# Output products of sixteen latent experts: 64 instead of 128 columns, token halves in different columns of the array

## What was changed

Each of the two output products of an expert takes 64 columns of weights instead of 128 and writes 64 partitions: half 0 of the tokens partitions 0 to 63 of bank 6, half 1 partitions 64 to 127 of bank 7. The two are issued one behind the other, after the front of an odd item. ScalarE copies 64 partitions without the factor, and the product with `lat_up` takes the 64 rows that its half of the tokens has. The order at the end of the stage changes accordingly.

```diff
--- before.py
+++ after.py
@@ -689,9 +689,13 @@
 
 
             x, par = j % 2, j // 2
-            pe.wait_ge(s_weighted, n + 1)
-            nc.tensor.matmul(bank[6 + x][:, :], B0["expert"][:, par, 2 * HID:2 * HID + 2 * LAT], G0["prod"][:, j % RING, :],
-                             start=False, stop=last, skip_group_check=True).then_inc(s_back, 1)
+            pe.wait_ge(s_weighted, n + 2 - x)
+            nc.tensor.matmul(bank[6 + x][LAT * x:LAT * (x + 1), :], B0["expert"][:, par, 2 * HID + LAT * x:2 * HID + LAT * (x + 1)],
+                             G0["prod"][:, j % RING, :], start=False, stop=last, skip_group_check=True).then_inc(s_back, 1)
+
+        def back_pair(pe, n, j, last=False):
+            back_product(pe, n, j, last)
+            back_product(pe, n + 1, j + 1, last)
 
         def mix0_logits():
             nc.tensor.wait_ge(s_m0_w, 1)
@@ -760,10 +764,10 @@
                         for x in range(2):
                             nc.tensor.matmul(bank[6 + x][:, :], zeros_bf[:, 0:P], zeros_bf[:, 0:SEQ],
                                              start=True, stop=False, skip_group_check=True)
-                    if j >= BACK_LAG:
-                        back_product(pe, n - BACK_LAG, j - BACK_LAG)
-                    elif not first:
-                        back_product(pe, n - BACK_LAG, j - BACK_LAG + BLOCK)
+                    if j % 2 and j >= BACK_LAG:
+                        back_pair(pe, n - BACK_LAG, j - BACK_LAG)
+                    elif j % 2 and not first:
+                        back_pair(pe, n - BACK_LAG, j - BACK_LAG + BLOCK)
 
             def shared_out(r):
                 nc.tensor.matmul(bank[r][:, :], zeros_bf[:, 0:P], zeros_bf[:, 0:SEQ], start=True, stop=False,
@@ -777,20 +781,18 @@
             pe.wait_ge(s_prod, 2)
             mix0_blocks(pe, block_of)
             last = 2 * E0 - 1
-            back_product(pe, last - 2, BLOCK - 3)
             pe.wait_ge(s_weighted, last)
             shared_out(0)
             shared_out(2)
-            back_product(pe, last - 1, BLOCK - 2, last=True)
-            pe.wait_ge(s_weighted, last + 1)
+            back_pair(pe, last - 1, BLOCK - 2, last=True)
             shared_out(1)
             shared_out(3)
-            back_product(pe, last, BLOCK - 1, last=True)
             for t in range(NT):
                 if t % 4 == 0:
                     pe.wait_ge(s_acc, t // 4 + 1)
-                mm = nc.tensor.matmul(bank[t // 2][:, (t % 2) * D:(t % 2 + 1) * D], N0["acc"][:, t * P:(t + 1) * P],
-                                      B0["lat_up"], start=False, stop=True, skip_group_check=True)
+                rows = slice(LAT * (t // 4), LAT * (t // 4 + 1))
+                mm = nc.tensor.matmul(bank[t // 2][:, (t % 2) * D:(t % 2 + 1) * D], N0["acc"][rows, t * P:(t + 1) * P],
+                                      B0["lat_up"][rows, :], start=False, stop=True, skip_group_check=True)
                 if t % 2:
                     mm.then_inc(s_out0, 1)
 
@@ -829,8 +831,8 @@
             mix0_blocks(act, block_of)
             for x in range(2):
                 act.wait_ge(s_back, 2 * E0 - 1 + x)
-                nc.scalar.activation(N0["acc"][:, x * SEQ:(x + 1) * SEQ], bank[6 + x][:, :],
-                                     ACT.Identity, scale=0.5).then_inc(s_acc, 1)
+                rows = slice(LAT * x, LAT * (x + 1))
+                nc.scalar.activation(N0["acc"][rows, x * SEQ:(x + 1) * SEQ], bank[6 + x][rows, :], ACT.Identity).then_inc(s_acc, 1)
 
         route0_steps = [0]
```

## The program it belongs to

```python
x2 = x.reshape(-1, d)
shared = x2 @ sw1.T * _sqrelu(x2 @ swg.T) @ sw2.T
xl = x2 @ Wdown.T                                  # 1024 x 64
...
acc = jnp.zeros_like(xl)
for e in range(E):                                 # 16
    ye = xl @ rw1[e].T * _sqrelu(xl @ rwg[e].T) @ rw2[e].T
    acc = acc + w_dense[:, e:e + 1] * ye           # 1024 x 64
out = shared + acc @ Wup.T
```

## Baseline

| | |
|---|---|
| time, median of 3 runs | 726.75 us (722.49 to 730.27) |
| the profiled execution: its time, its span | 730.62 us, 728.7 us |
| TensorE matmul busy over the span | 690.4 us (95%) |
| VectorE, ScalarE, GpSimd busy | 462.1, 377.6, 336.2 us |
| granted clock of TensorE, whole span | 0.974 |
| output products of the experts | first starts at 399.7 us, last at 456.8 us, 64 records of 592 ns |

### Its profile

The page is one execution under the profiler, slowest core; times in us unless marked ns, Lnnn a source line. Parts: engine busy times, 40 slices in busy tenths (PEclk is TensorE's granted clock), DMA queues, the critical chain, the costliest instruction groups (busy, mean ns, idle before and its releaser), DMA issues.

```text
span 728.7 us, 12610 instructions
## 1 busy us (share of the span) xinstructions
PE 690.4 (95%) x3785; PEld 530.6 (73%) x3788; DVE 462.1 (63%) x1143; ACT 377.6 (52%) x778; POOL 336.2 (46%) x410
## 2 busy tenths in 40 slices
PE   3889999999999999999999999998999999999996
PEld 2678888988889888888977666875443345877775
DVE  6467667675775766667365787786687985233333
ACT  2456556464665646556154665277576775222221
POOL 4665582265733566254233347295200000577774
PEclk9999999999999999999899999997799999999999
DMA  6100110010100300000006563034443202123331
GB/s 220 52 16 30 30 45 15 1 41 20 58 0 0 109 2 0 0 0 0 1 4 207 176 205 96 1 61 73 81 70 51 40 23 77 52 87 104 102 94 58
DMA packets 24100, 41.99 MB, mean 58 GB/s; under 512 B 5976, under 2 KB 12888, under 8 KB 24048
## 3 DMA queue, kind: packets, MB, share of 16 engines
q1 hardware_dynamic: 24048, 41.41, 20.7%
HBM read 33.89 MB, written 1.15 MB: 48 GB/s over the span
## 4 chain that ended last, share of the span: by engine, by line
PE 53%; issue 17%; POOL 15%; DVE 7%; ACT 4%; DMA 1%; POOLq 1%; SPq 1%; DVEq 0%; ACTq 0%
PE bank L341 7%; PE bank L1372 4%; PE bank L693 4%; POOL farena L508 4%; PE bank L1352 3%; PE bank L1748 3%; POOL rarena L1681 3%; PE bank L1792 2%; PE bank L1089 2%; DVE farena L1475 2%; PE bank L685 2%; PE bank L303 2%; PE bank L686 2%; DVE bank L415 2%; PE bank L1340 2%
## 5 line engine op out<-in xcount | busy, mean ns | idle before, releaser
L508 POOL TENSOR_TENSOR farena<-farena,small 128x128 f32<-128x128 f32 (+3 forms) x128 | 91.4, 720 | 173.6 <-DVE small L436 171.2
L370 ACT ACTIVATE farena<-bank,small 128x128 f32<-128x128 f32 (+3 forms) x128 | 67.6, 528 | 109.2 <-DVE small L415 108.4
L1475 DVE TENSOR_REDUCE farena<-bank 128x1 f32<-128x512 f32 x128 | 80.3, 685 | 16.0 <-PE bank L1352 15.6
L341 PE MATMUL bank<-xnT_hi,rarena 128*128 128x512 f32 x256 | 83.1, 407 | 1.5 <-DVE xnT_lo L125 1.4
L1446 ACT ACTIVATE farena<-bank 128x1024 f32<-128x1024 f32 x64 | 63.3, 1022 | 26.4 <-PE bank L1340 25.9
L363 ACT ACTIVATE rarena<-bank 128x512 fp32r<-128x512 f32 (+3 forms) x128 | 55.7, 435 | 39.2 <-PE bank L303 38.8
L422 DVE TENSOR_TENSOR rarena<-bank,rarena 128x512 fp32r<-128x512 f32 (+3 forms) x128 | 62.4, 487 | 4.9 <-ACT rarena L363 4.4
L415 DVE CUSTOM_DVE_ANT_0 bank<-bank,mask 128x128 f32<-128x128 f32 (+3 forms) x128 | 63.0, 492 | 1.8 <-PE bank L319 1.1
L447 DVE SCALAR_TENSOR_TENSOR rarena<-bank,small,rarena 128x512 fp32r<-128x512 f32 x64 | 47.7, 745 | 20.8 <-ACT rarena L393 20.8
L303 PE MATMUL bank<-ident,farena 128*128 128x128 f32 x320 | 57.1, 277 | 0.0
L1895 DVE TENSOR_TENSOR farena<-bank,farena 128x512 f32<-128x512 f32 x22 | 15.2, 692 | 65.9 <-PE bank L1748 65.9
(11 more groups left out here) (212 smaller groups left out, 1818.7 us busy)
## 6 DMA issues: line engine op xcount, KB each, us to landing
rarena<-routed SPq DMA_DIRECT2D x20, 512.0 KB, 4.0
rarena<-rarena SPq DMA_DIRECT2D x96, 64.0 KB, 2.3
farena<-in_m_chunk SPq DMA_DIRECT2D x33, 128.0 KB, 2.1
farena<-in_w_qk SPq DMA_DIRECT2D x16, 256.0 KB, 2.6
farena<-in_m_expert SPq DMA_DIRECT2D x16, 192.0 KB, 2.6
farena<-in_w_v SPq DMA_DIRECT2D x4, 512.0 KB, 3.4
farena<-in_w_o SPq DMA_DIRECT2D x4, 512.0 KB, 3.3
X<-in_x SPq DMA_DIRECT2D x2, 512.0 KB, 4.5
```

The costliest lines, as they stand in the source:

```text
L341: mm = nc.tensor.matmul(out, lhs, rhs, start=(m == 0), stop=(m == len(terms) - 1))
L370: nc.scalar.activation(prob[:, uu % 4, tri(i):tri(i) + w], score_bank[i % 2][:, 0:w], ACT.Exp, bias=neg_max[:, i:i + 1], scale=-1.0, accum ...
L508: nc.gpsimd.tensor_tensor(p, p, row_inv[:, uu % 2, i:i + 1].broadcast_to((P, (i + 1) * P)), ALU.mult).then_inc(s_prob, 1)
L1475: nc.vector.tensor_reduce(L1b["row_max"][:, q % 2, i, 2 * (n // QT % 2) + j:2 * (n // QT % 2) + j + 1], turn_bank("score", 2 * n + j), X_AXIS,
```

## Timing with the edit

The edit saved 0.76% of the run time.

| | before | after |
|---|---|---|
| time, median of 11 runs | 727.45 us (722.49 to 733.57) | 721.22 us (716.03 to 724.89) |
| first output product to first product with `lat_up`, in the profiled execution | 57.59 us | 51.84 us |
| TensorE busy in that stretch | 57.54 us | 50.35 us |

The ratio is 0.9924, with a 95% interval of 0.9895 to 0.9952: the kernel is faster by about 0.8%, which is 5.5 us (the two medians lie 6.2 us apart). The stretch of the stage alone is 5.75 us shorter, so the gain was made there. (The spans of the two profiled executions, 728.7 and 718.9 us, differ by more; single runs of one kernel are up to 11 us apart.)

What follows compares the result with a forecast made beforehand. VectorE, no longer TensorE, was to bound the latent-expert stage: 0.25 to 0.28 us less an item over 28 items, 7 to 8 us, plus about 1 us at the end, gave 726.75 - 8 = about 718.5 us, range 713.5 to 724.5.

Steps and rivals of the forecast that it cites:

- run side by side: Latent-expert stage, TensorE: a pair's two products in different 64-column parts overlap, as four column-part products take 1.05 us together.
- The bound after the change: Latent-expert stage: TensorE at 2.75 us a pair of items no longer bounds; VectorE does, at 3.0 us with gaps.
- The term for the pair of products: TensorE in the latent-expert stage: two output products side by side cost 0.9 us of the 2.75 us a pair.
- the forecast of about 3.0 us for a pair of items: Latent-expert stage: VectorE's load and the chain through the engines give 1.50 to 1.53 us an item.
- the four operations of a pair of items: VectorE in the latent-expert stage: four operations at 0.72 us each, 2.9 us a pair, 3.0 with gaps.
- The loop: Latent-expert stage, the 28 items behind the first few: 0.25 to 0.28 us less an item, 7 to 8 us.
- The end of the stage: End of the latent-expert stage: one product more saved, but last items wait for VectorE slowed by GpSimd; about 1 us net.
- the stages behind only shift: Stages after the latent experts: they shift as they are, since TensorE leads into them.
- The way to the other side: Latent-expert stage: TensorE waits and products queue, 3.56 + 0.3 us a pair, kernel 731 us; slower by over 1%: 0.05.

## Afterwards

### Why the prediction was right in its direction and size, and where it was wrong

**The main cause of the gain is that the two output products of an expert run side by side in different columns of TensorE.** Their four records take 1.08 us together; with both products put into the same 64 columns, all else unchanged, they take 1.93 us, and the kernel takes 732.89 us instead of 721.22. This step of the prediction, read from products in four column parts elsewhere in the kernel before (1.05 us for four), was right. The kernel in which the two halves take different columns but each product stands by itself behind its own front took 735.22 us: different columns alone do not give the gain either. The Trainium skill, TensorEngine Tiling (Array Packing), Key Properties, says that different tiles of the array can load weights and multiply in parallel; the trace agrees, with four weight loads in 0.20 us.

**The bound after the change was wrong.** The prediction took 2.75 us of TensorE for a pair of items (2 x 0.92 for the fronts and 0.9 for the pair of products, which is 2.74) and said that TensorE would no longer be the bound, VectorE would, with 3.0 us. The term for the pair of products was too small: it costs 3.05 - 8 x 0.23 = 1.21 us, not 0.9. With VectorE's second operation and ScalarE's square cut to a quarter, and GpSimd's splits nearly left out, the pairs of items still came every 3.05 us. So TensorE's own time for a pair of items, 3.05 us, stayed above VectorE's busy time, 2.93 us (worked out below), and not the other way round. That the forecast of about 3.0 us for a pair of items lies near the measured 3.20 is in part luck: the 3.0 were VectorE's, and TensorE's missing 0.3 us brought it to almost the same figure.

**What was missing is a cost of 0.34 us each time TensorE goes from 128 columns to 64 and back.** A front matmul takes 0.23 us, a float32 product 0.86. The cost showed up in three kernels: 3.05 - 8 x 0.23 - 0.86 = 0.35 us a pair in the changed one; 3.90 - 3.56 = 0.34 with both products in the same 64 columns; 2.12 - 1.78 = 0.34 for every item with products in different columns but one by one, which took 735.22 us. In the trace, no weights are loaded ahead across such an edge: the front's weights go in 1.01 us behind the start of the pair, when its matmuls are through, where before they went in 0.43 us behind the start of the product. The Trainium skill, TensorEngine Tiling (Array Packing), Key Properties, says that changing the tiling mode drains TensorE; the three kernels agree with it, and the runs put a price on it here. Over 14 pairs it is 4.8 us that were not counted. The number types are not the cause: with the same float32 products between the same fronts, but 128 columns wide, two products one behind the other and two fronts took 3.56 us, with nothing on top.

Part of this cost could be read before the change. The prediction compared durations of records, 1.05 us for products in four column parts in the second layer and 1.02 us for one full product, and took 0.9 us from that. But the matmul behind the column parts started 561.39 - 560.41 = 0.98 us after them, and not 0.86:

```profile
560.41 1.05 PE L1372 MATMUL bank<-farena 128*17 128x512 f32 x8
561.39 0.49 PE L1352 MATMUL bank<-rarena 48*128 48x512 f32 x1
```

**VectorE was sized about right.** For each item VectorE does two operations: it multiplies the gate with the value, which it reads from PSUM, and then multiplies that product with the token weights, with both inputs in SBUF. The prediction had 2.9 us for the four operations of a pair of items and 3.0 with the gaps. In the loop after the change, from 400 to 440 us, VectorE was idle for 3.4 of 40 us; so it was busy for 36.6, which is 2.93 us for a pair of 3.20. That is close to TensorE's 3.05, and a slow operation of VectorE holds up the next products or the next front. The slow ones were those with the token weights, up to 1.20 us and 0.86 in the mean, beside GpSimd's split of expert weights. With the splits cut to 2 of 256 columns this operation took 0.69 us and the mean pair 3.08 us. So the contention with GpSimd, which was hidden behind a saturated TensorE before, cost about 0.12 of the 0.15 us by which the mean pair exceeded 3.05. A shorter square on ScalarE alone brought the mean pair to 3.14 us; both figures come from one execution each. The operation that reads one of its inputs from PSUM took 0.69 us with the splits and without. The Trainium skill, SBUF — State Buffer, Who interferes with whom, says that a VectorE tensor_tensor with both inputs in SBUF contends with GpSimd's reads, one blocking the other for a whole instruction; that fits which of the two operations grew, while no run here shows the lock itself. Beside GpSimd's memset of 3.52 us at 440.19, which only writes, the operation with the token weights kept its 0.69 us.

**The sum.** The loop was to give 7 to 8 us; it gave 14 x (3.56 - 3.20) = 5.0, as a pair of items took 3.20 us and not 3.0. The end of the stage was to give 1 us; it gave 7.75 - 7.03 = 0.7. The stretch became 5.75 us shorter and the kernel 5.5 us faster (ratio 0.9924, 0.9895 to 0.9952) instead of 8. The 721.22 us lie in the range of 713.5 to 724.5, but the gain stayed within 1%, which had a chance of 0.41, while over 1% had 0.54. (726.75 - 8 is 718.75; the forecast put 718.5.) That the stages behind only shift agrees with the medians; the two profiled executions can't show it, as the part behind the stage is 2.5 us shorter in the one after (268.99 against 271.46 us).

**What the parts are worth**, by the stretch of the stage: pairs in the program, with 128 columns still, 57.59 to 58.67 us (+1.1; in time, 727.82 us, no difference measured); then 64 columns in the same place, 63.04 us (+4.4); then different columns, 51.84 us (-11.2). The first two steps cost time each, and only the third, which needs both of them, wins more than they cost.

**The way to the other side** that the prediction named, queued products and a wait in each pair with 731 us, is near what the kernel with both products in the same columns took, 732.89 us; but there it was the change of width, not a wait on VectorE, that came on top of the two queued products. The shorter lag by itself, with pairs of 128 columns, cost 0.06 us a pair and not 0.3.

### What to carry to other kernels

In this kernel two products of half the array's columns ran side by side only where they went to different columns and stood next to each other in the program; one by one, or in the same columns, they were slower than the full-width form, because each change of width costs. Count those changes, and take the cost of a matmul group from the distance to the matmuls on either side, not from the duration of its own records, which do not show that the next weights were not loaded ahead. When the bound engine gets faster, work out the next one with its slow cases and not with its mean: contention that was hidden behind the old bound can set the pace of single turns.

### What the runs showed of the hardware

- The change from matmuls of 128 columns to 64 and back cost 0.34 to 0.35 us with float32 products between float32r fronts, the same for one product, for two in a queue and for two side by side; with 128 columns throughout, it was nothing.
- Two float32 products of 64 x 512 in different column halves took 1.08 us, against 1.02 for one of 128 columns and 1.93 for two in the same half.
- A VectorE multiplication of 128 x 512 with both inputs in SBUF took 0.69 us alone, up to 1.20 us in the loop beside GpSimd's operations that read SBUF, and 0.69 us beside GpSimd's memset; the one with an input in PSUM stayed at 0.69.
